# Quantised cross-attention inside a two-layer decoder: biases for two units at a time, six code buffers, weight jobs and loads placed elsewhere

**Profiler page.** One profiled execution on the slowest core, in us unless ns is written; L12 is line 12 of the kernel. 1 busy time (PEld: TensorE's weight loads), 2 busy tenths in 40 slices (PEclk: granted clock), 3 DMA queues, 4 the chain that ended last, 5 costly groups with the idle time before them and its releaser, 6 DMA issues. The chain is left out here.

```text
span 2094.1 us, 28285 instructions
## 1 busy us (share of the span) xinstructions
PE 1718.0 (82%) x9718; PEld 865.9 (41%) x9718; DVE 1355.3 (65%) x2764; ACT 1120.2 (53%) x1870; POOL 256.8 (12%) x223
## 2 busy tenths in 40 slices
PE   8987587839888887827757298999999679998998
PEld 3543243404444443423312144545454334684443
DVE  2556577959889986545524667787877473335545
ACT  1675657528888888205525257667767341124421
POOL 1120023410000000130010532130310100001000
PEclk9989798959999988858968599999999989999999
DMA  8377958449999999275854457466654230010001
GB/s 327 121 249 251 319 182 305 150 105 192 197 200 201 203 201 197 87 282 107 184 149 91 131 107 149 90 143 111 149 110 89 53 142 1 21 61 0 1 1 40
DMA packets 542699, 298.40 MB, mean 142 GB/s; under 512 B 465889, under 2 KB 491361, under 8 KB 537825
## 3 DMA queue, kind: packets, MB, share of 16 engines
q1 hardware_dynamic: 537056, 277.65, 55.3%
q0 software_dynamic: 5504, 18.94, 3.3%
HBM read 136.72 MB, written 45.90 MB: 87 GB/s over the span
## 5 line engine op out<-in xcount | busy, mean ns | idle before, releaser
L1159 DVE TENSOR_REDUCE sm_part<-sm_X 128x1 f32<-128x512 f32 x512 | 315.1, 684 | 37.0 <-PE sm_X L1105 36.8
L1184 ACT ACTIVATE sm_count<-sm_E,sm_bias,sm_qs 128x1024 int16<-128x1024 f32 x256 | 305.3, 1203 | 48.0 <-DVE sm_bias L1167 18.8
L1105 PE MATMUL sm_X<-room 96*128 96x512 bf16 x512 | 208.2, 409 | 32.9 <-PEq L681 25.5
L1105 PE MATMUL sm_E<-room 96*128 96x512 bf16 x512 | 168.0, 413 | 9.1 <-ACT sm_count L1184 9.0
L1764 PE MATMUL ca_bank<-ca_WH,ca_XH 128*128 128x512 bf16 x384 | 147.0, 383 | 11.9 <-DVE ca_G L1933 11.9
L1764 PE MATMUL ca_bank<-ca_WL,ca_XH 128*128 128x512 bf16 x384 | 147.0, 383 | 0.0
L1764 PE MATMUL ca_bank<-ca_WH,ca_XL 128*128 128x512 bf16 x384 | 146.8, 382 | 0.0
L1885 ACT ACTIVATE ca_e<-ca_bank,ca_bia,ca_rq 128x128 f32<-128x128 f32 (+3 forms) x128 | 78.8, 616 | 116.2 <-DVE ca_bia L1947 115.8
L1130 PEld LDWEIGHTS sm_O<-room,sm_codeT 128*128 128x128 f16 x2048 | 87.5, 98 | 112.5 <-DMA sm_codeT<-sm_count 59.3
L1130 PE MATMUL sm_O<-room,sm_codeT 128*128 128x32 bf16 x2048 | 92.6, 179 | 37.7 <-DMA sm_codeT<-sm_count 37.2
L2500 PE MATMUL ff_bank<-lx_fw_X,lx_fw_W 128*128 128x512 f16 x512 | 112.6, 383 | 0.0
(11 more groups left out here) (386 smaller groups left out, 3499.1 us busy)
## 6 DMA issues: line engine op xcount, KB each, us to landing
ternary<-room SPq DMA_DIRECT2D x24, 1024.0 KB, 5.0
room<-in_l0f_g SPq DMA_DIRECT2D x8, 2048.0 KB, 10.7
room<-in_l0f_u SPq DMA_DIRECT2D x8, 2048.0 KB, 10.0
room<-in_l0f_d SPq DMA_DIRECT2D x8, 2048.0 KB, 11.5
fx_TW<-ternary SPq DMA_DIRECT2D x4, 3072.0 KB, 11.0
fx_TW<-ternary POOLq DMA_DIRECT2D x24, 512.0 KB, 4.6
room<-key_parts SPq DMA_DIRECT2D x48, 128.0 KB, 2.9
slot_out<-ex_out SPq DMA_DIRECT2D x23, 256.0 KB, 2.2
```

Of the source, the lines that this page charges most:

```text
L1105: return nc.tensor.matmul(dst, QS[:, u * P:(u + 1) * P], KS[:, at:at + 512], start=True, stop=True)
L1159: nc.vector.tensor_reduce(part[:, u, q:q + 1], pX[:, n % XB, :], AX.X, ALU.max).then_inc(x_out, 1)
L1184: nc.scalar.activation(count[:, u % RING, half * HALF:(half + 1) * HALF], pE[:, half, :], ACT.Exp, bias=bias[:, u:u + 1], scale=qs[:, u:u ...
```

**Old kernel.**

| what | value |
|---|---|
| median of 3 runs | 2091.64 us (2089.81 to 2095.58) |
| profiled execution, its own time | 2095.85 us |
| profiled execution, span of the trace | 2094.1 us |
| TensorE busy (matmul) | 1718.0 us (82%) |
| VectorE busy | 1355.3 us (65%) |
| ScalarE busy | 1120.2 us (53%) |
| mean granted TensorE clock | 0.902 |
| first matmul of the query codes | 188.7 us from the span's start |
| first matmul of the key codes | 260.6 us |
| first matmul of the softmax stage | 454.1 us |
| first and last start of its exponentials | 468.6 and 831.8 us |

**Reference program.**

```python
def _fq_sym(x, axis):
    s = jnp.max(jnp.abs(x), axis=axis, keepdims=True) / 127.0
    s = jnp.maximum(s, 1e-08)
    q = jnp.clip(jnp.round(x / s), -127.0, 127.0) * s
    return x + jax.lax.stop_gradient(q - x)
...
q = (x @ Wq + bq).reshape(1, B * N, H, hd)
kv = (cond @ Wkv + bkv).reshape(1, -1, 2, H, hd)
k, v = (kv[:, :, 0], kv[:, :, 1])
...
q = _fq_sym(q * scale, axis=-1)
k = _fq_sym(k, axis=-1)
v = _fq_sym(v, axis=2)
attn = jnp.einsum('bhqd,bhkd->bhqk', q, k)
attn = jax.nn.softmax(attn.astype(jnp.float32), axis=-1)
attn = _fq_unsigned(attn, axis=-1)
out = jnp.einsum('bhqk,bhkd->bhqd', attn, v)
out = jnp.transpose(out, (0, 2, 1, 3)).reshape(B, N, C)
return out @ Wp + bp
```

**Modification.** In the softmax stage the buffers of codes and of transposed codes go from four to six, the values of a unit are taken four steps behind instead of three, and the three small VectorE instructions that make the biases run for two units at a time instead of four. In the query stage three ternary jobs run instead of five, at steps 2, 4 and 6; the key stage takes twelve instead of ten, at every step of 1 to 15 that is no multiple of 4 (before: steps 2 to 11). The first four context tiles are loaded along with the two weight matrices ahead of the query stage. The loads of the first two heads' keys are issued without a wait between or behind them, on one semaphore for each slot. The tiles `mid`, `lo` and `rest` are no longer allocated for the query stage.

```diff
@@ quantise_rows
-        x_in = [sem(f"x_in{s}") for s in range(BODY)]
...
-            return jobs[n - 2] if 2 <= n < 2 + len(jobs) else None
+            return jobs.get(n)
...
-            if keys:
-                for s in range(BODY):
-                    load(s, s)
             steps(sp, step)
...
                 for h in range(KSLOTS):
                     load_head(sp, KS, KSd, k_in, h)
-                    sp.wait_ge(k_in, 48 * (h + 1))
@@ quantised_cross_attention
-            q_in, k_in = sem("qs_in"), sem("ks_in")
+            q_in, k_in = sem("qs_in"), [sem(f"ks_in{n}") for n in range(KSLOTS)]
...
+                xin = psb("xin", [P, 4, DT, P])
+                x_in = [sem(f"x_in{s}") for s in range(4)]
...
                         sp.dma_start(Wq[:], c.dram["l0x_wq"].rearrange("(k p) n -> p k n", p=P)).then_inc(wq_in, 16)
+                        ctx = c.dram["ctxT"].rearrange("(k p) t -> p k t", p=P)
+                        for s, x in enumerate(x_in):
+                            sp.dma_start(xin[:, s], ctx[:, :, s * P:(s + 1) * P]).then_inc(x, 16)
                         sp.dma_start(Wkv[:], c.dram["l0x_wkv"].rearrange("(k p) n -> p k n", p=P)).then_inc(wkv_in, 16)
...
                     quantise_rows(c, "cq", False, Wq, wq_in, c.row("l0x_bq"), float(HD) ** -0.5, QSd, qscale,
-                                  range(9, 14))
+                                  {2: 9, 4: 10, 6: 11})
                 quantise_rows(c, "ck", True, Wkv, wkv_in, c.row("l0x_bk"), 1.0, KSd, None,
-                              range(14, Ternary.Q), (V, vmax, vscale, VC, KS, QS, KSd, QSd, k_in, q_in))
+                              dict(zip((n for n in range(1, CT) if n % 4), range(12, Ternary.Q))),
+                              (V, vmax, vscale, VC, KS, QS, KSd, QSd, k_in, q_in, xin, x_in))
@@ load_head
-                     KSd[part, h * HD:(h + 1) * HD, :]).then_inc(k_in, 16)
+                     KSd[part, h * HD:(h + 1) * HD, :]).then_inc(k_in[h % KSLOTS], 16)
@@ quantised_softmax
-    RING = 4
-    LEAD, LAG = 5, 3
-    GROUP = 4
+    RING = 6
+    LEAD, LAG = 5, 4
+    GROUP = 2
...
-                    sp.wait_ge(k_in, 48 * h)
+                    sp.wait_ge(k_in[h % KSLOTS], 48 * (h // KSLOTS))
...
-                    pe.wait_ge(k_in, 48 * (u // TT) + 48)
+                    pe.wait_ge(k_in[u // TT % KSLOTS], 48 * (u // TT // KSLOTS) + 48)
```

More of the change, by code:

```diff
@@ L679, in quantise_rows @@
     SENT = 16 * (3 if keys else 1)
-    V, vmax, vscale, VC, KS, QS, KSd, QSd, k_in, q_in = kept or [None] * 10
+    V, vmax, vscale, VC, KS, QS, KSd, QSd, k_in, q_in, xin, x_in = kept or [None] * 12
     with st:
-        xin = sb("xin", [P, BODY, DT, P]) if keys else None
         raw, code, kf = (sb(n, [P, 2, D]) for n in ("raw", "code", "kf"))
         mx, rs, sc = (sb(n, [P, 2, H]) for n in ("mx", "rs", "sc"))
-        hi, mid, lo = (sb(n, [P, 2, DT, 2, P], BF16) for n in ("hi", "mid", "lo"))
-        rest = sb("rest", [P, 2, DT, P])
+        hi, mid, lo = (sb(n, [P, 2, DT, 2, P], BF16) if keys or n == "hi" else None for n in ("hi", "mid", "lo"))
+        rest = sb("rest", [P, 2, DT, P]) if keys else None
         vabs = c.XT[:, 0, :].rearrange("p (s d) -> p s d", s=2)
```

**Effect.** The edit saved 1.4% of the run time.

The changed kernel took 2062.33 us (median of 4 runs, 2057.08 to 2065.31) against 2093.61 us of the kernel before in the same runs: 31.3 us less, a ratio of 0.9861 with a 95% interval of 0.9841 to 0.9882. The profiled execution was the fastest of the four, with a span of 2055.4 us.

| stretch | before, us | after, us | difference |
|---|---|---|---|
| start to first query tile | 194.5 | 194.1 | -0.4 |
| first to last query tile | 53.6 | 34.7 | -18.9 |
| last query tile to first key tile | 18.2 | 15.9 | -2.3 |
| first to last key tile | 145.8 | 137.2 | -8.6 |
| last key tile to first exponential | 56.5 | 54.0 | -2.5 |

The account below looks back on a forecast made before the run. The prediction took VectorE to bound the softmax stage and ternary jobs to set the query stage's step. It summed 8 + 15 - 10 + 4 + 3 = 20 us, giving 2071 us, between 2053 and 2087.

Parts of the forecast that it names:

- Query stage: Query stage: a ternary job sets the step; two jobs fewer, with free steps between, save about 15 us.
- The 10.5 us taken for a job: Query stage: stores stand 10.5 us apart, far more than a row's own work of about 4 us on VectorE.
- Key stage: Key stage: steps take 11.4 us with a job and 7.3 without, so two more jobs cost about 8 us.
- Its end: End of the key stage: the added jobs cost perhaps 2 us more there.
- Softmax stage: Softmax stage: VectorE is nearest its limit; more lag against more bias work gains some 8 us.
- 25 us were counted back for one more unit: Softmax stage: one more unit of lag, about 2.8 us, covers VectorE's waits for scores and returns 25 us.
- The price set for 32 more bias groups: Softmax stage: 32 more bias groups put about 17 us of work on VectorE.
- Loads: Early context tiles take some 4 us off the 8.0 us wait and slow start; key loads release softmax 3 us earlier.

**Why the prediction was right about the direction, and wrong about two stages.**

The main cause of the measured 31.3 us is where the ternary weight jobs stand. With the jobs put back to five in the query stage and ten consecutive ones in the key stage, and all else as changed, the kernel took 2085.9 us; with them moved, 2062.3. The traces split this into three parts: two jobs fewer, with free steps between the other three, shorten the query stage by 17.0 us (51.7 to 34.7); two more consecutive ones lengthen the key stage by 9.2 (142.9 to 152.1); a free step after every three jobs shortens it by 14.9 (152.1 to 137.2). The free steps decide: with the jobs moved, but the key stage's twelve in consecutive steps, the kernel took 2082.3 us, which the noise does not tell from the 2085.9. The rest, 8 us against the kernel before, belongs to what else was changed, by the traces the early context tiles and the key loads; no run takes these out alone.

- **Query stage: a job sets the step, so two jobs fewer, with free steps between, save about 15 us.** The size held: 18.9 us between the two traces, 17.0 with the jobs alone changed. That jobs hold up the other work shows in VectorE's idle time, 14.8 us before and 2.0 after. But a job has no fixed price here either: from one row tile to the next it took 3.7 us without a job, 9.2 in the mean with each of the five consecutive jobs (6.6 to 13.3), and 6.6 with each of the three that stand between free steps. The 10.5 us taken for a job was the longest of four distances between stores (9.0 to 10.5). No run separates fewer jobs from free steps in this stage.
- **Key stage: pays about 8 us for two more jobs, at 11.4 us a step with a job and 7.3 without.** This step failed: the stage became 8.6 us shorter. The price itself was right for consecutive jobs: two more of them cost 9.2 us. What was missed is that steps are not independent. A chain runs from one job to the next (store landed, signs, magnitudes, TensorE's sum), and VectorE idles while it is waited for; a free step takes 6 to 7 us wherever it stands, but among jobs it lets the chain catch up, and the steps with a job become shorter: 11.3 us in the mean with consecutive jobs, 10.1 with free steps between them (the last job, which has no work for VectorE, not counted). With equal work VectorE idled 26.2 and 12.0 us.
- **Its end: perhaps 2 us more.** Not seen: from the last key tile to the first exponential it took 54.0 us with the last job at the stage's last tile, and 53.2 with the jobs put back.
- **Softmax stage: VectorE is nearest its limit, the new numbers give some 8 us.** This step failed: 363.2 us before, 363.7 after, and the kernel with the old numbers put back took 2059.3 us. The pace is set by the transposes of the codes. Their queue issues them with hardly a rest, at 196 to 197 GB/s (key loads included) in both kernels, and with half of each transpose left out the stage took 341.6 us. Whether the issue or the transfer of a transpose is the slow part is open. The waits of TensorE for codes and of VectorE for scores were read as the effect of too little lag, and 25 us were counted back for one more unit. More lag and deeper buffers did not speed up the queue, which is slower on average than the engines (363.7 us with whole transposes, 341.6 with half): 18 us of TensorE's waits for codes went, and waits came elsewhere, 14.0 us of TensorE's for key loads and more of ScalarE's for TensorE. The price set for 32 more bias groups, 17 us, was about right: VectorE's busy time grew by 12.1 us, and with half of each transpose left out the stage took 325.1 us with the old three numbers and 341.6 with the new ones, a difference of 16.5. With whole transposes it did not show, as VectorE was idle for 47.1 of the 363.2 us before.
- **Loads: 4 us from early context tiles, off an 8.0 us wait and the slow start behind it, and 3 from the key loads.** The stretches concerned became 2.3 and 2.5 us shorter, 4.8 of the 7 us. Of the 8.0 us the tile's load was only the last 2.9 (257.75 to 260.62); before that TensorE waited for the query stage to end, whose last store had to land, and that wait stayed. So did the slow start: the key stage's first product still took 5.94 us for 8 matmuls, against 3.60 for the next such product; TensorE had been idle for 5.04 us before it.

The total was forecast at 20 us and came to 31.3. The key stage with its end was missed by 18.6 us to the good side (10 lost forecast, 8.6 gained), the softmax stage by some 8 to the bad side. The two errors partly cancelled, and that the time lay in the range was luck in that part: one term had the wrong sign and one no effect.

**What to carry to other kernels.**

Background work that all engines take part in was cheaper here with a free step after every three pieces: compare the idle time of the busiest engine, and do not only multiply the step times with and without such a piece, since these depend on their neighbours. Before more buffers or more lag are given to a stage, look at the queue that fills the buffers: here it issued with hardly a gap, more lag and buffers only changed the names of the engines' waits, and half the bytes took 22 us off the stage. A change that costs some 16 us can look free while another resource hides it, so the three softmax numbers are worth trying again, in the old direction, once the transposes are lighter.

**What the runs showed of the hardware.**

The softmax stage, mostly transposes with some key loads among them, moved 196 to 197 GB/s in the two kernels with hardly a pause between issues, while plain transfers in the query stage of the kernel before went up to twice that. The window (columns as above) of four microseconds there:

```profile
238.00:242.00 4.00, 1.10 (x3) 0.93 (x4) 0.89 (x5) 3.97 (x6) 0.00 (x0) 0.50 1.03 388
```

The Trainium skill, page "Advanced Engine Details and Errata", section "X-Bar Transpose (TRN2)", says that transposing DMAs are as fast as regular ones, at 350 to 400 GB/s. The measurement differs and decides here: 197 GB/s of mostly transposes at a DMA share of 1.14, against 388 GB/s of plain transfers at a share of 1.03, both in the kernel before.

A wait of TensorE cost twice in the query stage of the kernel before: first the wait, then a product at the lower clock level of 1.2 GHz (granted clock 0.50 from 211 to 214 us). TensorE's timeline of the kernel before:

```profile
201.75 3.68 PE L785 MATMUL cq_K<-cx_Wq,XT 128*128 128x512 f32 x8
...
210.23 0.59 PE L165 MATMUL cq_m<-tw_asum,ones 128*128 128x2 f32 x2 [4.36 <-ACT tw_junk L156]
210.67 6.70 PE L785 MATMUL cq_K<-cx_Wq,XT 128*128 128x512 f32 x8
```

After 4.36 us of waiting for ScalarE, the eight matmuls of the next product took 6.70 us; eight of them took 3.68 us in the same stage where TensorE had not waited. The mean granted clock of the stage was 0.78; with three jobs and free steps between them it was 1.00. What the clock gave is a part of the query stage's gain that the forecast did not name, and no run separates it from the waits.
